# Last attention stage: scores computed twice, the second time with the keys on partitions and the maxima as contraction rows

**Profile.** How to read it: one execution, slowest core, us unless ns; L and a number is a source line. 1 busy time by engine, 2 the same in 40 slices (tenths; PEclk the granted TensorE clock), 3 DMA queues, 4 the chain that set the end, 5 groups by cost and what they waited for, 6 DMA issues and landing times.

```text
span 269.3 us, 5522 instructions; the slowest of 8 cores (259.7 to 269.3 us)
## 1 busy us (share of the span) xinstructions
PE 240.1 (89%) x1994; PEld 195.3 (73%) x1994; DVE 154.1 (57%) x349; ACT 143.6 (53%) x486; POOL 126.9 (47%) x140
## 2 busy tenths in 40 slices
PE   1489749899999998998899999999989998899994
PEld 1457527687888876875788888897859987677763
DVE  2562472965555797552455555555193339699863
ACT  1335614476666562345755555555344457676760
POOL 2066063478883688410943365333362793873000
PEclk9858985999999999999999999999997999999999
DMA  6759955333332000300010000000000000000000
GB/s 84 214 131 249 279 176 170 97 101 85 88 88 86 0 2 0 101 9 2 2 39 0 2 0 2 1 2 0 2 15 1 2 0 0 2 2 12 4 16 24
DMA packets 11146, 14.11 MB, mean 52 GB/s; under 512 B 1008, under 2 KB 7920, under 8 KB 11120
## 3 DMA queue, kind: packets, MB, share of 16 engines
q1 hardware_dynamic: 11120, 13.76, 19.2%
HBM read 13.43 MB, written 0.33 MB: 51 GB/s over the span
## 4 chain that ended last, share of the span: by engine, by line
PE 58%; DVE 15%; ACT 8%; DMA 7%; issue 5%; SPq 3%; POOL 2%; DVEq 0%; POOLq 0%
PE pA L656 12%; PE pY L656 10%; PE pB L656 10%; PE pS L656 9%; PE pT_ L733 5%; PE pO L656 5%; ACT prob L523 5%; DMA staging<-in_k_rest 4%; DVE nmx L1081 3%; DMA staging<-in_k 3%; DVE prob L1043 1%; PE pY L965 1%; PE pT_ L965 1%; DVE kT L1075 1%; DVE nmx L1196 1%
## 5 line engine op out<-in xcount | busy, mean ns | idle before, releaser
L523 ACT ACTIVATE prob<-pS,nmx 128x128 f32<-128x128 f32 x160 | 56.2, 378 | 31.3 <-DVE nmx L1081 31.3
L386 POOL TENSOR_TENSOR prob<-prob,rden 128x512 f32<-128x512 f32 x40 | 40.8, 1039 | 59.7 <-DVE rden L1090 59.4
L1081 DVE TENSOR_REDUCE nmx<-pS 128x4 f32<-128x512 f32 x40 | 25.7, 684 | 31.6 <-PE pS L656 31.6
L523 ACT ACTIVATION_READ_ACCUMULATOR prob<-pS,nmx 128x1 f32 x160 | 34.7, 217 | 0.0
L514 ACT ACTIVATE pT<-pT_ 128x512 f32<-128x512 f32 x29 | 17.6, 608 | 26.7 <-PE pT_ L733 26.6
L733 PE MATMUL pT_<-ident,prob 128*128 128x128 f32 x160 | 24.7, 277 | 2.3 <-POOL prob L386 1.3
L656 PE MATMUL pS<-kT,qT 64*128 64x128 f32 x320 | 23.2, 284 | 3.3 <-ACT prob L523 3.0
L656 PEld LDWEIGHTS pS<-kT,qT 64*128 64x128 f32 x320 | 19.5, 187 | 7.6 <-issue 7.1
L733 PEld LDWEIGHTS pT_<-ident,prob 128*128 128x128 f32 x160 | 19.1, 142 | 7.3 <-issue 3.4
L1075 DVE COPY kT<-pB 128x512 f32<-128x512 f32 x20 | 13.8, 688 | 18.3 <-PE pB L656 18.3
L656 PE MATMUL pO<-pT,V 128*64 128x128 f32 x320 | 21.9, 279 | 0.7 <-ACT pT L514 0.7
(11 more groups left out here) (242 smaller groups left out, 569.7 us busy)
## 6 DMA issues: line engine op xcount, KB each, us to landing
staging<-in_k SPq DMA_DIRECT2D x5, 320.0 KB, 9.2
staging<-in_v SPq DMA_DIRECT2D x4, 320.0 KB, 3.1
staging<-in_q SPq DMA_DIRECT2D x3, 320.0 KB, 2.8
strA<-in_wo SPq DMA_DIRECT2D x1, 800.0 KB, 13.5
strB<-in_wo SPq DMA_DIRECT2D x1, 800.0 KB, 4.9
staging<-in_q_rest SPq DMA_DIRECT2D x3, 240.0 KB, 3.1
row<-in_rows SPq DMA_DIRECT2D x1, 640.0 KB, 7.0
staging<-in_w SPq DMA_DIRECT2D x2, 320.0 KB, 2.8
```

The costliest lines, as they stand in the source:

```text
L386: pool.tensor_tensor(v, v, rden[:, u % 2, hh, :].unsqueeze(2).broadcast_to([P, B, N]), ALU.mult).then_inc(norm_done, 1)
L523: last = nc.scalar.activation(prob[:, u % 2, hh, b * N:(b + 1) * N], pS[hh][:, b * N:(b + 1) * N], ACT.Exp, bias=nmx[:, u % 2, hh, b:b + 1 ...
L1081: nc.vector.tensor_reduce(nmx[:, u % 2, hh, :], pS[hh][:, :].rearrange("p (b n) -> p b n", b=B), AX.X, ALU.max, negate=True).then_inc(m_do ...
```

**Timings so far.**

| what | value |
|---|---|
| median of 3 runs | 269.05 us (268.89 to 290.91) |
| profiled execution, its own time | 271.37 us |
| span of its slowest core (core 2) | 269.3 us |
| spans of the eight cores | 259.7 to 269.3 us |
| busy share: PE, weight load, DVE, ACT, POOL | 89%, 73%, 57%, 53%, 47% |
| chain that ended last | PE 58%, DVE 15%, ACT 8%, DMA 7% |
| 240 to 250 us: PE, DVE, ACT, POOL busy | 10.00, 9.24, 7.24, 4.07 us |
| granted TensorE clock from 210 us on | 1.00 |

**Computes.**

```python
x = _L0_xattn_ref(...)      # layer norm, self-attention, cross-attention, GELU feed-forward
# last stage; H = 20 heads of D = 8, TEXT_LEN = 77, 51 further context rows ("ip")
q    = _split_heads(x @ Wq.T, H)
k    = _split_heads(text @ Wk.T, H);    v    = _split_heads(text @ Wv.T, H)
k_ip = _split_heads(ip @ Wk_ip.T, H);   v_ip = _split_heads(ip @ Wv_ip.T, H)
out  = merge(softmax(q @ k.T * sm_scale) @ v) + merge(softmax(q @ k_ip.T * sm_scale) @ v_ip)
return out @ Wo.T + bo + x
```

**Modification.** Windows are handled two at a time (10 rounds). The scores are computed with queries stationary, as before, but only for the maxima. The negated maxima, split in two parts for each segment, are written by GpSimd into four free columns of each head's stack of queries, and the stack is transposed again; the key stack holds the segment masks in the same rows. A second product with keys stationary and a block-diagonal copy of the transposed queries gives scores that are already shifted and have the keys on partitions. Their exp feeds the value product directly. Each product is now made as two of 64 rows by 256 columns for each window. The masked keys are all built before the first round; buffers and banks are moved.

```diff
+SUPER = 2
+ROUNDS = W1 // SUPER
+ROW_PAIRS, PAIRED = 2, 2
+BLOCK = PAIRED * N
 # GpSimd
-                pool.tensor_tensor(kbd[w % KBD_SLOTS]..., kT1 ..., head_mask ..., ALU.mult)   # 512 columns
+                pool.tensor_tensor(kbd[w]..., kT1 ..., pair_mask ..., ALU.mult)               # 256 columns
+            def shift_halves(i):
+                pool.wait_ge(mx1_done, 2 * (i + 1))
...
+                for w in range(SUPER):
+                    pool.tensor_tensor(slots[w][:, :, :, 0:2], tops[:, w], zero..., ALU.add).then_inc(mhi_done, 1)
+                for w in range(SUPER):
+                    pool.wait_ge(mhi_done, SUPER * i + w + 1)
+                    last = pool.tensor_tensor(slots[w][:, :, :, 2:4], tops[:, w], slots[w][:, :, :, 0:2].bitcast(F32), ALU.subtract)
+                last.then_inc(m_split, 1)
 ...
+            for w in range(2 * QGROUP, W1):
+                block_keys(w)
+            for i in range(ROUNDS):
+                shift_halves(i)
+                if i == 0:
+                    residual(3)
 # ScalarE
-                    nc.scalar.activation(pT[:, w % 2, :], pT1[w % 2][:, :], ACT.Copy).then_inc(t1_done, 1)
-                    nc.scalar.activation(prob1[:, w % 4, :, :], prob1[:, w % 4, :, :], ACT.Exp).then_inc(e1_done, 1)
+            def block_queries(i):
+                act.wait_ge(t1_full, i + 1)
+                if i >= 2:
+                    act.wait_ge(st_full, 2 * (i - 1))
+                for h in range(PAIRED):
+                    last = nc.scalar.activation(qbd[i % 2][:, :, h, :], pY0[:, 0:SUPER * N]..., ACT.Copy, scale=pair_mask[:, h:h + 1])
+                last.then_inc(qbd_done, 1)
+            def weights1(i):
+                act.wait_ge(st_full, 2 * (i + 1))
+                if i >= 2:
+                    act.wait_ge(av1_full, SUPER * (i - 1))
+                nc.scalar.activation(prob1[i % 2], pTO[:, :], ACT.Exp).then_inc(e1_done, 1)
+            for s in range(1, ROUNDS + LAG1_V):
+                if s == 1:
+                    query_copy(1)
+                if s - LAG1_S >= 0 and s - LAG1_S < ROUNDS:
+                    weights1(s - LAG1_S)
+                if s in SUMS_AT:
+                    output_copy(SUMS_AT[s])
+                if s == 3:
+                    for b in range(2, B):
+                        query_high(b)
+                if s - 1 < ROUNDS:
+                    block_queries(s - 1)
+                if s == 2:
+                    input_copies(1)
+                if s in QUERY_AT:
+                    query_copy(QUERY_AT[s])
 # TensorE
+            def round_scores(i):
...
+                for w in range(SUPER):
+                    for r in range(ROW_PAIRS):
+                        rows = row_pair(r)
+                        last = mm(pS[r][:, w * BLOCK:(w + 1) * BLOCK], qT1[rows, j % 4, at * N:(at + 1) * N],
+                                  kbd[SUPER * i + w][rows, :], True, True)
+            def shifted_transposes(i):
+                pe.wait_ge(m_split, i + 1)
+                if i == 0:
+                    pe.wait_ge(qT1_done, 2)
+                else:
+                    pe.wait_ge(qbd_done, i)
+                for w in range(SUPER):
+                    last = nc.tensor.transpose(pY0[:, w * N:(w + 1) * N], rows_of(b, g), ident[:, :])
+                last.then_inc(t1_full, 1)
+            def shifted_scores(i):
+                pe.wait_ge(qbd_done, i + 1)
+                if i >= 1:
+                    pe.wait_ge(e1_done, i)
+                for w in range(SUPER):
+                    for r in range(ROW_PAIRS):
+                        last = mm((pT_, pO)[r][:, w * BLOCK:(w + 1) * BLOCK], kT1[rows, at:at + N],
+                                  qbd[i % 2][rows, w, :, :]..., True, True)
+            def window_values(w):
...
+                if g == 0:
+                    if b == 0:
+                        pe.wait_ge(xT_done, 2)
+                        pe.wait_ge(q_split, B)
+                    else:
+                        pe.wait_ge(o_copied, b)
+                        pe.wait_ge(r1_done, b)
...
+            for s in range(1, ROUNDS + LAG1_V):
+                if s == 1:
+                    feed_forward(1, FT)
+                if s < ROUNDS:
+                    round_scores(s)
+                if s == 3:
+                    for b in range(2, B):
+                        queries(b)
+                if 0 <= s - LAG1_S < ROUNDS:
+                    shifted_scores(s - LAG1_S)
+                i = s - LAG1_V
...
+                    window_values(SUPER * i)
+                    window_values(SUPER * i + 1)
...
+                if s - 1 < ROUNDS:
+                    shifted_transposes(s - 1)
+                if s == 2:
+                    input_transposes(1)
+                if s in QUERY_AT:
+                    query_transposes(QUERY_AT[s])
 # VectorE
-                for sg, (s0, s1) in enumerate(SEGS):
-                    last = nc.vector.tensor_tensor(prob1[:, w % 4, :, s0:s1], sc[:, :, s0:s1], top[:, sg, :]..., ALU.add)
+            def maxima1(i):
+                scores = pS_[:, :].rearrange("p (j n) -> p j n", n=N)
+                for sg, (s0, s1) in enumerate(SEGS):
+                    nc.vector.tensor_reduce(top[:, i % 2, sg, :], scores[:, :, s0:s1], AX.X, ALU.max, negate=True).then_inc(mx1_done, 1)
```

More of the change, by code:

```diff
@@ L60 @@
 FILL_AT = STEPS - 2
+CONSTS = 16 * 4
 KV_AT = {PAIRS + 2: 0, PAIRS + 3: 1}
 WARM_UP = 18
-LAG1_T, LAG1_V = 2, 4
+LAG1_S, LAG1_V = 2, 3
+OUTPUT_AT = {7: 0, 9: 1, 12: 2}
+SUMS_AT = {5: 0, 7: 1, 10: 2}
+SUPER = 2
 QGROUP = VCH // P
 GROUPS = W1 // QGROUP
-KBD_SLOTS = 8
-QUERY_AT = {4: 2, 6: 3}
+ROUNDS = W1 // SUPER
+QUERY_AT = {3: 2, 4: 3, 5: 4}
 K_STACKS = 2
+ROW_PAIRS, PAIRED = 2, 2
+BLOCK = PAIRED * N
 HALF = INNER // 2
@@ L209, in build @@
         kv_raw += [v_flat[:, v_end - (i + 1) * 2 * C:v_end - i * 2 * C] for i in range(2)]
[L210 to L214, removed]
+        assert FT * T <= v_end - 2 * 2 * C and UNIT + 2 * C <= 2 * T
+        k2_hi, v2_hi, v2_lo = (split[name][i][:, :, :].rearrange("p k n -> p (k n)") for name, i in (("k2", 0), ("v2", 0), ("v2", 1)))
+        q_stack = [k2_hi[:, b * UNIT:(b + 1) * UNIT].rearrange("p (h s d) -> p h s d", h=H1, s=4) for b in range(B)]
+        shifts = k2_hi[:, 0:B * UNIT].rearrange("p (h s d) -> p h s d", h=B * H1, s=4)[:, :, 3, :]
+        k_stack = [t[:, :, :].rearrange("p k n -> p (k n)")[:, 0:UNIT].rearrange("p (h s d) -> p h s d", h=H1, s=4)
                    for t in (qT, kT)]
+        qbd = [v2_hi[:, i * SUPER * BLOCK:(i + 1) * SUPER * BLOCK].rearrange("p (w h n) -> p w h n", w=SUPER, h=PAIRED)
+               for i in range(2)]
         c_text, c_ip = (staging[:, i * KC * T:(i + 1) * KC * T].rearrange("p (k b n) -> p k b n", k=KC, b=B) for i in range(2))
-        kT1 = staging[:, 2 * KC * T:2 * KC * T + W1 * N]
+        kT1 = v2_lo[:, 0:W1 * N]
         wo3_at = 2 * KC * T + W1 * N
@@ L220, in build @@
         vx = [vz[:, i * H1 * 32:(i + 1) * H1 * 32] for i in range(2)]
-        kbd = [split[name][i][:, k * T:(k + 1) * T] for name in ("k1", "v1") for i in range(2) for k in range(2)]
+        kbd = [split[name][i][:, k * BLOCK:(k + 1) * BLOCK] for name in ("k1", "v1") for i in range(2) for k in range(INNER // BLOCK)]
+        assert len(kbd) == W1
         qT1 = c_all[:, :, :, :].rearrange("p s k n -> p (s k) n")
-        prob1 = prob[:, :, :, :].rearrange("p a h (q n) -> p (a h) q n", q=QH)
+        prob1 = [prob[:, i, :, :].rearrange("p a n -> p (a n)") for i in range(2)]
         wq_main = strB[:, 0:C]
-        assert 2 * T + UNIT <= 2 * KC * T
         xT = staging[:, 0:T]
@@ L230, in build @@
         o_raw = v_flat[:, 2 * OGROUPS * N + N:2 * OGROUPS * N + N + OGROUPS * N]
-        pA, pB, pS0, pS1, pT_, pO, pY0, pY1 = (es.enter_context(nc.psum_tensor(n, [P, 512], F32)) for n in
-                                               ("pA", "pB", "pS0", "pS1", "pT_", "pO", "pY0", "pY1"))
+        pA, pB, pY0, pY1 = (es.enter_context(nc.psum_tensor(n, [P, 512], F32)) for n in ("pA", "pB", "pY0", "pY1"))
+        pS_, pTO = (es.enter_context(nc.psum_tensor(n, [P, 1024], F32)) for n in ("pS", "pTO"))
+        pS0, pS1 = pS_[:, 0:512], pS_[:, 512:1024]
+        pT_, pO = pTO[:, 0:512], pTO[:, 512:1024]
         pS = [pS0, pS1]
@@ L238, in build @@
         q_at = [pS0[:, 0:C], pS1[:, 0:C], pY1[:, 0:C], pY1[:, C:2 * C]]
-        pT1 = [pT_, pY0]
         qT_at = [pY0 if j < 2 else pB for j in range(GROUPS)]
[L241 to L246, removed]
+        y1 = [(pB if b < B - 1 else pY0)[:, 0:C] for b in range(B)]
+        o1, sums1, r1 = pA[:, 0:OGROUPS * N], pY1[:, 0:N], pB[:, 0:OGROUPS * N]
         def yout(b):
@@ L469, in _ @@
                 key_halves(b)
-            for w in range(KBD_SLOTS):
+            for w in range(2 * QGROUP):
                 block_keys(w)
[L472 to L476, removed]
-                block_keys(w)
-                if w in (Q1 + LAG1_V + KBD_SLOTS - 1, W1 - 1):
```

(213 more changed lines are left out.)

90 lines of the change are left out of this document (51 added, 39 removed).

**Estimate beforehand.** The prediction took a loop through values, transposes and ScalarE's masked copies, 2.8 to 2.9 us a round, as the bound. Start +4.8 us and rounds -3.5 us gave +1.3 us, so 270.3 us, range 264.5 to 276.

**Outcome.** The edit cost 2.2% of the run time.

The changed kernel takes 274.78 us in the median of 4 runs (274.23 to 275.88), the kernel before 268.97 us. The ratio is 1.022, with a 95% interval of 1.017 to 1.027: slower, by about 2%. One execution of the kernel before, of 290.91 us, is a slow one and stands outside the ratio. 270.3 was forecast, with a range of 264.5 to 276.

The account below looks back on a forecast made before the run.

Parts of the forecast that it names:

- What VectorE gives back: Last stage: subtraction leaves VectorE, which falls from about 2.97 us to about 1.3 us per two windows and no longer limits.
- The start: Start of the last stage: first values at an estimated 235.5 us instead of 230.75, 4.8 us later.
- The wait that was named: Before the first values: they wait for the last two items' queries and their copy and split, as sums share that bank.
- The rounds: First to last values: ten rounds with three outputs and late query transposes take about 29.5 us, 3.5 us less than before.
- The loop through ScalarE: Each round: shifted scores, values, two transposes, then ScalarE's masked copies before the next shifted scores; about 2.8 to 2.9 us.
- The tail stays: End of the last stage, after the last values: no change in its length.
- The sum: Whole kernel: +4.8 us at the start and -3.5 us in the rounds give +1.3 us.
- Its slow side: Rounds lengthened to 3.3 us by small GpSimd operations or changes of tile shape: 275 us; chance of slower 0.27.
- Within 2%: Whole kernel: time within 2% of the kernel before, chance 0.53.

**Why the prediction was right in its range and short by 4.5 us.**

The main cause of the measured outcome is the late start of the value products, together with the half clock behind it. The values wait until the last two items' queries are copied and split, because the sums share a PSUM bank with them. That wait is 2.5 us of a start that is 4.5 us later. TensorE is idle in it, and its granted clock falls to 0.50 (the 1.2 GHz level) between the start of the wait and 1.8 us into it, for about 10 us. With the queries put in another bank and nothing else of note changed, the kernel took 269.9 us against 269.8 before the change (ratio 1.0023, interval 0.998 to 1.007), where the change as made has 1.022. The last stage, from the load of the exp table to the last result, then took 44.6 to 45.8 us in seven of eight cores, against 48.3 to 49.5 as made and 43.1 before the change.

- **What VectorE gives back.** That VectorE falls out of the limits was right: 12.8 us of maxima in place of 29.7 us of maxima and subtractions.
- **The start, forecast 4.8 us later.** Right: counted from the load of the exp table, the first values come after 11.4 us in place of 6.9, 4.5 us later. The wait that was named is 2.5 us of it; with that wait gone the first values still come after 8.8 us, and what makes up these other 1.9 us was not tested. 0.9 us of the wait is an exp that ScalarE runs ahead of the queries' copies.
- **The rounds, forecast 29.5 us from the first to the last values, 3.5 us less than before.** This is the first of two steps that failed. 31.5 to 33.1 us were measured, 0 to 1.5 us less than before. The mechanism at full clock was right and even too dear: with the 2.5 us hole filled by 22 transposes that nobody reads, the values took 28.7 us in six of eight cores. What was missed is that the forecast hole would slow the work behind it: the granted clock is 0.50 there, and the eight matmuls of four products take 0.43 us in place of 0.22. That costs 2.8 to 4.4 us (the larger figure in two cores in which the clock fell once more, 39.6 us after the table load), and the filled hole took the ratio from 1.022 to 1.0105. The hole is not the only thing that brings the half clock: with the queries in another bank and no such hole, the clock fell for some 3 us in six cores and for about 10 in one, in four of these already 8.9 to 9.2 us after the table load, while TensorE was at work on the first values. TensorE's load up to there is thin, 5.95 us busy in 8 us against 6.55 before the change; that it brings these falls is not shown by itself, as none came there with the hole filled behind the same load. The Trainium skill, TensorE: Matmul & The Clock Gate, section "What's actually happening", says that the throttled clock is the default and that activity releases it. The trace of the changed kernel agrees: 0.50 with the stretch without a matmul, and 1.00 again some 10 us later, after rounds in which TensorE was busy for up to 2.00 of 2.00 us.
- **The loop through ScalarE.** Named as the bound of a round, and real: with the transposes and masked copies ahead of the value products the values took 28.4 us in four cores, even with a half clock at their start. The two masked copies take 0.84 us, where 0.76 was forecast. But the same edit delayed the start by 1.7 us or more, so the whole kernel gained little (ratio 1.0146, interval 1.006 to 1.023, which overlaps that of the change as made).
- **"The tail stays".** Missed, the second step that failed: from the last values to the last result it is 5.0 us or more in place of 3.24. 0.8 us of it is VectorE's order: with the last inversion ahead of the third item's result it is 4.17 us. The rest is read from the chain and was not tried: the third item's output product now follows the last values, and the last spread waits for its bank. Where the clock falls there too, the end is up to 5.9 us.
- **The sum.** Stage before, 43.1 us; +4.5 for the start, -1.5 to +0.2 for the rounds, +1.7 to +2.6 for the end; core by core the stage comes to 48.3 to 49.5. That is 5.2 to 6.4 us more, and the medians differ by 5.8. The forecast of +1.3 lacked the clock (about 3 us) and the end (1.7).
- **The range.** Its slow side, 275 us, was reached by luck as far as the reason goes. It had been argued from rounds lengthened to 3.3 us by small GpSimd operations or changes of tile shape. The runs don't show that: with the hole filled the rounds took 28.7 us, less than the 29.5 forecast. The time came there through the half clock and the end, which the forecast did not name.

"Within 2%" had been thought the likeliest; the ratio of 1.022 lies just beyond, and its interval, 1.017 to 1.027, has 2% inside it.

Open: whether the change would beat the kernel before once the start, the rounds' order and the end are all mended. With three such edits together it was still 0.7% slower, as the clock fell in every core; 7 us of filler products to hold it cost more than they saved.

**What to carry to other kernels.**

A forecast pause of TensorE has two prices: its own length, and the work behind it at half clock. When an edit lets first products wait for a late input, ask which buffer or bank makes them wait; moving two small results to another bank was worth 1.4 to 2% here. Look at TensorE's load ahead of the pause too: with the pause gone the thin start was still followed by a fall of the clock, in four of eight cores before any other wait. And read PE busy together with the granted clock: a stretch with PE 100% busy did half the work.

**What the hardware showed that I had not expected.**

- One pause of 2.5 us, behind 8 us in which TensorE was busy for 5.95 us, came with about 10 us at half clock, in all eight cores. The cores run the same program in the same order, and the clock still fell at different times, 8.9 to 10.7 us after the table load, and in two of them once more, 39.6 us after it.
- The clock can fall while TensorE is at work. With the late queries in another bank and no pause over 0.8 us since the table load, it fell in four of eight cores 8.9 to 9.2 us after that load, as the first values ran.
- Transposes are enough to bridge such a pause: with 22 of them, 2.55 us, the clock stayed at 1.00 in all eight cores for the next 25 us and more.
- A product of 128 columns with f32 operands stands in the trace as two matmuls of 0.11 us each, a transpose of the same size as one of 0.11 us. As filler, or in a sum, one is twice the other.
